# Layer 0's edge loop in groups of four steps, with one scatter matmul of 512 columns a step

### What does this kernel compute?

```python
h = silu(edge_length_embedded @ W_mlp1 / sqrt(10))      # 10 features of an edge -> 100
ew = h @ W_mlp2 / sqrt(100)                             # -> 4 x 64
wa, wb, wc, wd = ew[:, :64], ew[:, 64:128], ew[:, 128:192], ew[:, 192:]
g0, g1 = f0[edge_src], f1[edge_src]                     # 64 and 64 x 3
y0, y1 = edge_attr[:, 0], edge_attr[:, 1:4]
m0a = wa * g0 * y0[:, None]
m0b = wb * einsum('eum,em->eu', g1, y1) / sqrt(3.0)
m1a = wc[:, :, None] * g0[:, :, None] * y1[:, None, :]
m1b = wd[:, :, None] * g1 * y0[:, None, None]
s_mid = segment_sum(concatenate([m0a, m0b], axis=1), edge_dst)
v_mid = segment_sum(concatenate([m1a, m1b], axis=1), edge_dst)
```

### What does the change do?

The loop works in quads, groups of four steps, without a hardware loop. ScalarE scales the gathered rows by the edge's components as soon as they land: one activation for the four blocks times y0, and three that each scale two blocks (the scalar block into its place, a vector block into a side place `t`) by y1's components. VectorE makes four one-hot matrices in one instruction, adds the three side blocks into the dot product (two instructions a quad), and multiplies the blocks in place with the edge weights of the four steps (three instructions a quad). TensorE scatters a step by one matmul of 512 columns with the unscaled one-hot. The first MLP product is one matmul of 512 columns for four steps. Its features are no longer turned on TensorE: the setup stage writes them to DRAM, step by step, and a transfer brings 10 x 4 x 128 of them turned. The gathers take their indices directly from `srcI`.

```diff
 setup stage
+for b in range(KB):
+    sp.wait_ge(s_p10, b + 1)
+    sp.dma_start(rec10[b * P:(b + 1) * P, :, :], c10[b % 2][:, :, :]).then_inc(s_r10[b % 2], 16)
-            pe.wait_ge(s_g10, 16 * b + 16)
-            for c in range(NBAS):
-                turn(g10[:, :].rearrange("k (e c) -> k c e", c=NBAS)[:, c, :])
+            nc.scalar.activation(c10[b % 2][:, :, :], g10[:, :].rearrange("k (e c) -> k c e", c=NBAS), ACT.Copy)
...
 edge loop, SyncE
+for q in range(NQ):
+    freed(sp, s_h, q - 1)
+    sp.dma_start(a10T[q % 2][:, :, :], rec10[4 * q:4 * q + 4, :, :].rearrange("s c e -> c s e")).then_inc(s_a[q % 2], 16)
 GpSimd
-gather_rows(pool, U, G, ib, gate, table[0], s_ib, s_g, s_gt)
+for k in range(K):
+    freed(pool, s_y, k - GS + 1)
+    pool.indirect_dma_start(G[:, k % GS, :], None, table[0], ...srcI[:, k:k + 1]...)
 ScalarE
-nc.scalar.activation(hid[j % 2][:, :], pH[j % 2][:, :], ACT.Silu, scale=1 / math.sqrt(NBAS))
-for m in range(1, 4):
-    ins = nc.scalar.activation(oh[j % 4][:, m, :], one[j % 2][:, :], ACT.Copy, scale=a4S[:, m, ds(k, 1)])
+nc.scalar.activation(hid[q % 2][:, :, :], pH[:, :, :], ACT.Silu, scale=1 / math.sqrt(NBAS))
+freed(act, s_m, k - 4 * NZ + 1)
+nc.scalar.activation(zt[:, zi:zi + 4, :], g, ACT.Copy, scale=a4S[:, 0, k:k + 1])
+for m in range(3):
+    to = slice(zi + 5 + m, ti + m + 1, ti - zi - 5)
+    ins = nc.scalar.activation(zt[:, to, :], g[:, 0:m + 2:m + 1, :], ACT.Copy, scale=a4S[:, 1 + m, k:k + 1])
 VectorE
-nc.vector.tensor_scalar(one[j % 2][:, :], iota[:, :], relS[:, ds(k, 1)], None, ALU.is_equal)
-nc.vector.tensor_scalar(oh[j % 4][:, 0, :], iota[:, :], relS[:, ds(k, 1)], a4S[:, 0, ds(k, 1)], ALU.is_equal, ALU.mult)
-nc.vector.tensor_tensor(prod[j % 2][:, 0:8:7, :], w[:, 0:2, :], g[:, 0:1, :]..., ALU.mult)
-nc.vector.tensor_tensor(prod[j % 2][:, 1:7, :]..., w[:, 2:4, :]..., g[:, 1:4, :]..., ALU.mult)
+def mark(q):   # four steps' one-hots
+    nc.vector.tensor_tensor(one[q % 2][:, :, :], pI[:, :]...broadcast_to([P, 4, P]), relS[:, 4 * q:4 * q + 4]..., ALU.is_equal)
+def dots(q):
+    nc.vector.tensor_tensor(z[:, :, 4, :], t[:, :, 0, :], t[:, :, 1, :], ALU.add)
+    nc.vector.tensor_tensor(z[:, :, 4, :], z[:, :, 4, :], t[:, :, 2, :], ALU.add)
+def three(q, b, w):
+    z = z_of(q)[:, :, b:b + 3, :]
+    nc.vector.tensor_tensor(z, pE[q % 2][:, :, w, :].unsqueeze(2).broadcast_to([P, 4, 3, MUL]), z, ALU.mult)
+def pair(q):
+    z = z_of(q)[:, :, 0:5:4, :]
+    nc.vector.tensor_tensor(z, pE[q % 2][:, :, 0:2, :], z, ALU.mult)
+def period(p):
+    mark(p); add(p - 2, 3); dots(p); add(p - 1, 0); three(p, 1, 2)
+    add(p - 1, 1); three(p, 5, 3); add(p - 1, 2); pair(p)
 TensorE
-nc.tensor.matmul(m[:, 0:4, :], o[:, 0, :], p[:, 0:4, :], start=True, stop=False)
-nc.tensor.matmul(m[:, 4:6, :], o[:, 1, :], p[:, 4:8:3, :], start=False, stop=False)
-for q in range(2):
-    nc.tensor.matmul(m[:, 4, :], o[:, 2 + q, :], p[:, 5 + q, :], start=False, stop=False)
-    ins = nc.tensor.matmul(m[:, 6 + q, :], o[:, 2 + q, :], p[:, 7, :], start=False, stop=(q == 1))
+nc.tensor.matmul(pM[k % 2][:, :], one[q % 2][:, s, :], z_of(q)[:, s, :, :], start=True, stop=True)
+def period(p):
+    for s in range(4):
+        scatter(p - 1, s)
+        edge_weights(p + 1, s)
+    hidden(p + 3)
```

More of the change, by code:

```diff
@@ L69, in ps, with ps2 @@
             return view if len(shape) == 2 else view.rearrange("p (b c) -> p b c", b=shape[1])
+        def ps2(self, name, shape):
+            banks = self.enter_context(nc.psum_tensor(name + self.tag, [P, 1024], F32))
+            return banks[:, :].rearrange("p (a b c) -> p a b c", a=shape[1], b=shape[2])
         def sem(self, name):
@@ L100, in build @@
     rec, rows = dram("step_rec", [KP, 5, P]), dram("step_rows", [4, KP + 1])
+    rec10 = dram("step_a10", [KP, NBAS, P])
     base0, x1, x3 = dram("base0", [NP, D]), dram("x1", [NP, D]), dram("x3", [NP, D])
@@ L841, in build @@
             a4S = st0.sb("a4S", [P, 4, KP])
-            a10S = st0.sb("a10S", [P, NBAS, KP])
             with Stage() as st:
@@ L870, in build @@
                 g10 = st.sb("g10", [P, NBAS * P])
+                c10 = [st.sb(f"c10_{j}", [P, NBAS, P]) for j in range(2)]
                 oh4 = st.sb("oh4", [P, 2, 4, P], BF16)
@@ L881, in build @@
                 s_w1, s_w2, s_gd, s_gs, s_gw = (st.sem(n) for n in ("s_w1", "s_w2", "s_gd", "s_gs", "s_gw"))
+                s_p10 = st.sem("s_p10")
+                s_r10 = [st.sem(f"s_r10_{j}") for j in range(2)]
                 s_g4, s_g10, s_kf, s_tr, s_cp = (st.sem(n) for n in ("s_g4", "s_g10", "s_kf", "s_tr", "s_cp"))
@@ L925, in _ @@
                                          gt[:, f, :, :]).then_inc(s_w2, 16)
+                        for b in range(KB):
+                            sp.wait_ge(s_p10, b + 1)
+                            sp.dma_start(rec10[b * P:(b + 1) * P, :, :], c10[b % 2][:, :, :]).then_inc(s_r10[b % 2], 16)
+                        for j in range(2):
+                            sp.wait_ge(s_r10[j], 16 * ((KB + 1 - j) // 2))
                         sp.wait_ge(s_w2, 64)
@@ L948, in _ @@
                             if b:
-                                pool.wait_ge(s_tr, 3 * KB + 14 * (b - 1) + 4)
+                                pool.wait_ge(s_tr, 3 * KB + 4 * b)
                             pool.indirect_dma_start(g4[:, :], None, rows(a4_pad), bass.IndirectOffsetOnAxis(ap=tki[:, b:b + 1], axis=0)).then_inc(s_g4, 16)
                             if b:
-                                pool.wait_ge(s_tr, 3 * KB + 14 * b)
+                                pool.wait_ge(s_p10, b)
                             pool.indirect_dma_start(g10[:, :], None, rows(a10_pad), bass.IndirectOffsetOnAxis(ap=tki[:, b:b + 1], axis=0)).then_inc(s_g10, 16)
@@ L1064, in _ @@
                         for b in range(KB):
[L1065 to L1069, removed]
+                            for c in range(4):
+                                act.wait_ge(s_tr, count + 1)
+                                nc.scalar.activation(a4S[:, c, b * P:(b + 1) * P], pT[count % 4][:, :], ACT.Copy).then_inc(s_cp, 1)
+                                count += 1
+                            act.wait_ge(s_g10, 16 * b + 16)
+                            freed(act, s_r10[b % 2], 16 * (b // 2))
+                            nc.scalar.activation(c10[b % 2][:, :, :], g10[:, :].rearrange("k (e c) -> k c e", c=NBAS), ACT.Copy).then_inc(s_p10, 1)
                         act.wait_ge(s_deg, 1)
@@ L1187, in build @@
                 with Stage() as se:
[L1188 to L1191, removed]
+                    NQ, GS, NZ = K // 4, 8, 3
+                    G = se.sb("G", [P, GS, D])
+                    w1 = se.sb("w1", [NBAS, NHID])
                     w2s = se.sb("w2s", [NHID, D])
-                    a10 = [se.sb(f"a10_{h}", [P, P]) for h in range(2)]
@@ L1194, in build @@
[L1194 to L1206, removed]
+                    a10T = [se.sb(f"a10T{j}", [NBAS, 4, P]) for j in range(2)]
@@ new lines, in build @@
+                    hid = [se.sb(f"hid{j}", [NHID, 4, P]) for j in range(2)]
+                    one = [se.sb(f"one{j}", [P, 4, P]) for j in range(2)]
+                    zt = se.sb("zt", [P, NZ * 32 + 24, MUL])
+                    pE = [se.ps2(f"pE{j}", [P, 4, 4, MUL]) for j in range(2)]
+                    pH = se.ps("pH", [NHID, 4, P])
+                    pM = [se.ps(f"pM{j}", [P, 2 * D]) for j in range(2)]
+                    pI = se.ps("pI", [P, P])
+                    s_w, s_z, s_c, s_i, s_y, s_v, s_p = (se.sem(n) for n in ("s_w", "s_z", "s_c", "s_i", "s_y", "s_v", "s_p"))
@@ new lines, in build, with z_of, t_of @@
+                    s_h, s_hs, s_e, s_one, s_m, s_acc = (se.sem(n) for n in ("s_h", "s_hs", "s_e", "s_one", "s_m", "s_acc"))
+                    s_g = [se.sem(f"s_g{j}") for j in range(GS)]
+                    s_a = [se.sem(f"s_a{j}") for j in range(2)]
+                    def z_of(q):
+                        return zt[:, q % NZ * 32:q % NZ * 32 + 32, :].rearrange("p (s b) c -> p s b c", s=4)
+                    def t_of(q):
+                        at = NZ * 32 + q % 2 * 12
+                        return zt[:, at:at + 12, :].rearrange("p (s m) c -> p s m c", s=4)
@@ L1207, in build, with periods @@
+                    def periods(do):
+                        for p in range(-3, NQ + 2):
+                            do(p)
                     with nc.Block() as block:
@@ L1209, in _ @@
                         def _(sp):
[L1210 to L1214, removed]
+                            sp.dma_start(w1[:, :], a["L0_gnn_W_mlp1"]).then_inc(s_w, 16)
+                            for q, c in enumerate((0, 1, 3, 2)):
                                 sp.dma_start(w2s[:, q * MUL:(q + 1) * MUL], a["L0_gnn_W_mlp2"][:, c * MUL:(c + 1) * MUL]).then_inc(s_w, 16)
+                            for q in range(NQ):
+                                freed(sp, s_h, q - 1)
```

(166 more changed lines are left out.)

### What does the profiler show before the change?

One profiled execution on the slowest core, in us unless ns is written; L12 is line 12 of the kernel. 1 busy time (PEld: TensorE's weight loads), 2 busy tenths in 40 slices (PEclk: granted clock), 3 DMA queues, 4 the chain that ended last, 5 costly groups with the idle time before them and its releaser, 6 DMA issues. The chain is left out here.

```text
span 7841.7 us, 122590 instructions
## 1 busy us (share of the span) xinstructions
PE 6342.1 (81%) x30994; PEld 4708.8 (60%) x30994; DVE 5130.4 (65%) x12853; ACT 1976.9 (25%) x6402; POOL 3580.6 (46%) x4450
## 2 busy tenths in 40 slices
PE   2369999999999976878875988898787777776883
PEld 1158888888888865666663533333335655554463
DVE  4857777777777754778777355555427888886536
ACT  1035444444454433111110200000111111111132
POOL 1003333333333313777772277777207776662000
PEclk7579999999999987788887855555796777777586
DMA  2121111111111133444442233333124333332101
GB/s 84 36 84 51 52 52 51 52 52 52 51 52 52 51 116 90 114 114 112 114 114 76 66 104 103 104 103 103 54 69 117 103 102 102 101 103 79 27 6 34
DMA packets 319412, 607.90 MB, mean 78 GB/s; under 512 B 92201, under 2 KB 195565, under 8 KB 318719
## 3 DMA queue, kind: packets, MB, share of 16 engines
q0 software_dynamic: 171200, 474.81, 21.4%
q1 hardware_dynamic: 140746, 123.45, 5.1%
q10 hardware_dynamic: 7200, 6.56, 0.2%
HBM read 548.80 MB, written 62.98 MB: 78 GB/s over the span
## 5 line engine op out<-in xcount | busy, mean ns | idle before, releaser
L281 POOL DMA_INDIRECT G<-table,ib x1760 | 1698.1, 965 | 479.1 <-issue 475.6
L187 POOL DMA_INDIRECT G<-table,ib x1760 | 1681.4, 955 | 470.2 <-issue 470.2
L539 PE MATMUL pM<-G,one 128*128 128x260 f32 (+1 forms) x3520 | 1101.3, 443 | 235.9 <-DVE G L404 165.3
L216 DVE TENSOR_TENSOR acc<-acc,pM 128x512 f32 (+1 forms) x1760 | 966.4, 549 | 477.2 <-PE pM L617 473.3
L617 PE MATMUL pM<-G,one 128*128 128x256 f32 x1760 | 978.9, 665 | 150.1 <-issue 76.3
L414 DVE TENSOR_TENSOR acc<-acc,pM 128x260 f32 (+1 forms) x1760 | 757.9, 431 | 351.8 <-PE pM L539 209.0
L539 PEld LDWEIGHTS pM<-G,one 128*128 128x128 f32 x3520 | 662.3, 210 | 542.3 <-DVE acc L414 261.8
L1257 ACT ACTIVATE oh<-one,a4S 128x128 f32<-128x128 f32 x2640 | 860.1, 389 | 0.8 <-DVE one L1279 0.8
L617 PEld LDWEIGHTS pM<-G,one 128*128 128x128 f32 x1760 | 423.6, 297 | 705.0 <-DVE one L607 596.4
L1336 PE MATMUL pM<-prod,oh 128*128 128x64 f32 x3520 | 682.8, 276 | 0.0
L1291 DVE TENSOR_TENSOR prod<-pE,G 128x128 f32<-128x128 f32 x880 | 257.1, 292 | 613.6 <-PE pE L1323 610.6
(11 more groups left out here) (303 smaller groups left out, 9329.9 us busy)
## 6 DMA issues: line engine op xcount, KB each, us to landing
G<-table,ib POOLq DMA_INDIRECT x3520, 2.8
far<-step_rec SPq DMA_DIRECT2D x224, 64.0 KB
table<-row SPq DMA_DIRECT2D x100, 128.0 KB, 1.7
table<-row SPq DMA_DIRECT2D x50, 132.0 KB, 1.7
table<-row SPq DMA_DIRECT2D x50, 130.0 KB, 1.9
base<-aux SPq DMA_DIRECT2D x50, 128.0 KB, 1.8
bs<-base SPq DMA_DIRECT2D x50, 128.0 KB, 2.6
x<-xo ACTq DMA_DIRECT2D x50, 128.0 KB, 2.6
```

The source lines that it names most:

```text
L187: pool.indirect_dma_start(G[j][:, :], None, rows, bass.IndirectOffsetOnAxis(ap=ib[:, j:j + 1], axis=0)).then_inc(s_g[j], 16)
L216: nc.vector.tensor_tensor(at, at, pM[j % R][:, :], ALU.add).then_inc(s_acc, 1)
L281: pool.indirect_dma_start(G[:, par * C + j, 0:ROW], None, tab, bass.IndirectOffsetOnAxis(ap=ib[:, par * C + j:par * C + j + 1], axis=0)).t ...
L539: nc.tensor.matmul(pM[j % R][:, :], one[:, par * C + j, :], G[:, par * C + j, :], start=True, stop=True).then_inc(s_m, 1)
```

### How fast was the old version?

| | |
|---|---|
| median of three runs | 7847.41 us |
| profiled execution | 7843.44 us, span 7841.7 us |
| TensorE busy | 6342.1 us (81%) |
| VectorE busy | 5130.4 us (65%) |
| GpSimd busy | 3580.6 us (46%) |
| ScalarE busy | 1976.9 us (25%) |
| mean granted TensorE clock | 0.803 |

### Did it help?

Change in run time: -10.5%.

The changed kernel took 7028.29 us (median of eight runs, 7023.64 to 7040.15) against 7850.71 us before: a ratio of 0.8955, interval 0.8944 to 0.8965, 822 us less. The forecast was 7077 us.

What follows compares the result with a forecast made beforehand. TensorE was taken to bound the old loop, 2209 us; 220 new quads of 6.5 us (1430 us) plus 15 us of ramp save about 765, setup some 5: 7077 us. Upper end 7255 us; slower-kernel case 7925 us.

Steps and rivals of the forecast that it cites:

- VectorE's sum, 6.1 us: New edge loop, VectorE per quad: adds 2.4, mark 0.6, triples 1.74, pair 0.6, dots with wait 0.8; 6.1 us.
- The new quad: New edge loop: four steps together take 6.5 us, 1430 us for 220 quads.
- The three sums: New edge loop, work per quad: TensorE 6.0 us, VectorE 6.1 us, ScalarE 5.7 us.
- 14 units of 0.43 us: TensorE per quad: scatters, edge weights and hidden product, in units of 256 columns; 6.0 us, where four old steps took 10.0.
- ScalarE, forecast at 5.7 us: New edge loop, ScalarE: four scalings and a share of the Silu, about 1.4 us a step, 5.7 a quad.
- the step from 6.1 to 6.5 us: New quad: allowance for three engines within 10%, coupled by two buffers of pM, not overlapping perfectly; quad taken as 6.5 us.
- The mis-sized term: the old loop: Edge loop before: 880 steps of 2.51 us, 2209 us, all on the path.
- 15 us of ramp: New edge loop: 15 us added to the 1430 us of its 220 quads.
- The setup: Stage ahead of the edge loop: shorter, giving some 5 us more.
- The upper end: New edge loop: granted clock of 0.82 makes TensorE's 6.0 us a quad 7.3; 7255 us in all; no chance given.
- The slower rival: New edge loop: unrolled instructions and small feature transfers stall each quad to 10.4 us; 7925 us; no chance given.
- the main sum: Whole kernel: loop saves about 765 us with ramp counted, shorter setup some 5 more; 7077 us.

### Why was the prediction right, and where its sum was off?

- **The main cause: TensorE's scatter.** A step used to scatter by six matmuls (256, 128 and four of 64 columns, 640 in all) and now does so by one of 512. The forecast said that TensorE bounded the old loop and that one wide matmul would relieve it. Measured both ways: with the six matmuls put back into the changed kernel the time rose by 587 us, from 7028 to 7616 us; with the single matmul alone in the old kernel its loop fell by 496 of the 808 us that the whole change takes from the loop. The scatter took 1.58 us a step before and takes 0.86 us. Most of what went is not columns but narrow matmuls: in the kernel with the six put back one of 64 columns held TensorE for 0.21 us, as much as one of 128 (0.22 us), so the 128 columns that went are worth only about 0.22 of the 0.72 us.
- **The other part: the work in quads (groups of four steps) and on ScalarE.** With one scatter matmul alone the old loop stays at 2.0 us a step, with TensorE busy 992 us of 1000 and VectorE 908. The rest of the change brings it to 6.48 us for four steps: 312 us more. The same rest is worth only 235 us while the scatter has six matmuls (7850.71 against 7615.71 us), so the two parts help each other. TensorE gains from the quads too. Four old steps took it 10.16 us (below) and its own pace for a quad is now 6.40: of the 3.76 us the scatters are 4 x 0.72 = 2.88, the transposes that are gone 0.12, and the MLP products, the first of them now one matmul for four steps, the remaining 0.8. That the quads would be needed was in the forecast only as VectorE's sum, 6.1 us; it holds.
- **The new quad: forecast 6.5 us, measured 6.48.** The three sums came out: TensorE's 14 units of 0.43 us are 6.0 us; VectorE's instructions 6.1 us against a steady 6.11 with TensorE relieved; ScalarE, forecast at 5.7 us, was busy 879 us of 1000, which is 5.7 us a quad. The loop took 1442 us against 1445 forecast. But the step from 6.1 to 6.5 us rested on no working, only on the remark that three engines this close will not overlap perfectly; that it came within 0.02 us is partly luck.
- **The 0.5 us between TensorE's 6.0 and the quad has two causes that the forecast did not name.** TensorE loses nearly 0.4 us at each quad's border, around the first MLP product and the first scatter. With an addition of VectorE left out the quads took 6.40 us whatever their place: that is TensorE's floor. What holds TensorE at the border was not tested. VectorE loses 1.0 us in every fourth quad, when it loads 16 node numbers into registers: with TensorE's first MLP product cut to a quarter, its quads took 6.11 us, and 6.37 in the mean with the long ones. Where the two meet, the quad is 6.48. The forecast blamed the two buffers of `pM`; they account for 0.08 us of it: a third one brought the mean quad to TensorE's 6.40, with VectorE's long one at 7.14 as before.
- **Three engines near full at once.** This, too, the forecast had. Sparing TensorE 0.64 us a quad gave 24 us in all, sparing VectorE one addition gave 14 us, and both together gave 163 us, with a quad of 5.76 us.
- **The mis-sized term: the old loop.** The forecast was 49 us too high, 41 of them because it took the old loop for 880 steps of 2.51 us, 2209 us, from one pair of adds. The loop lasted 2250 us. Two things were left out. The features were turned on TensorE by one more matmul (`pA`) in every fourth step, and no such step lay between the two adds. The products `pH` that open a step on TensorE show it, in the kernel before:

```profile
1001.67 0.46 PE L1318 MATMUL pH<-a10T,w1p 40*100 40x128 f32 x2
...
1004.09 0.28 PE L1308 MATMUL pA<-ident,a 128*128 128x128 f32 x1
1004.30 0.46 PE L1318 MATMUL pH<-a10T,w1p 40*100 40x128 f32 x2
...
1006.82 0.46 PE L1318 MATMUL pH<-a10T,w1p 40*100 40x128 f32 x2
...
1009.33 0.46 PE L1318 MATMUL pH<-a10T,w1p 40*100 40x128 f32 x2
```

The step with the transpose took 2.63 us, the others 2.51 to 2.52; 220 times 0.12 us are 26 us. The other 15 us went at the loop's start, for which the forecast allowed 15 us of ramp in the new loop and nothing in the old. The first add began 10.6 us into the loop (571.29 us), and the next four steps took 18.0 us where four later ones took 10.2, while the granted clock was low (0.50 in 560 to 580 us).
- **The setup.** Forecast 5 us shorter, measured 2 us, at the start of the clearing of `acc` that comes ahead of the loop (537.77 to 535.89 us). The 70 transposes of the setup are gone, but the seven copies on ScalarE that replace them take 2.49 us each, and the gathers behind them wait 31.8 us in all, where they had waited 25.1 us for the transposes.
- **The clock.** The upper end, 7255 us, rested on a granted clock of 0.82, seen in a loop with TensorE 81% busy. In the new loop it was 0.50 to 580 us and 1.00 from there to its end at 2000 us, with TensorE busy in the whole window of 600 to 1600 us. The 7255 us did not come about.
- **The slower rival** (unrolled instructions and the features' transfers stall each quad to 10.4 us) did not occur: ahead of the first MLP product, which reads the features, only the weight load idles, 0.33 us a quad, put down to issue and none of it to a transfer. Its 7925 us were also not added up as the rest: with the ramp and the shorter setup of the main sum, 10.4 us a quad give 7936.

The Trainium skill ("TensorE: Matmul & The Clock Gate", section "Architectural detail: the array is 16× 32×32, not 1× 128×128") says that TensorE's queue can pull a weight load ahead of matmuls in flight. The trace agrees inside a quad: a scatter's weight load starts 0.22 us ahead of it (1013.03 against 1013.25), under the edge weights' matmul, and the two follow at 1.29 us, which is their columns' 3 units of 0.43. At the border the load and its matmul start together (1016.95), and the next matmul follows at 0.96 us and not at 0.86.

The register load was not moved in any run. That it can be hidden is shown by the two kernels without the second addition and its wait. They load as often, and none of their quads is longer by 1 us for it: 6.40 us with TensorE's products whole, 5.76 with the first one cut, where VectorE is busy 996 us of 1000. Whether the addition or the wait ahead of it exposes the load, and whether an earlier place would hide it, is not shown.

### What carries over to other kernels?

Add up each engine's time for a period from the distances between the starts of its instructions, not from their busy times. Do it over a stretch long enough to hold what comes only every few steps: here a transpose in one of four steps and a register load in one of sixteen. A narrow matmul has a floor of its own (about 0.21 us here, for 64 columns as for 128), so move scaling from the stationary to the moving operand if that lets a step scatter in one wide matmul. Where two engines are within a few per cent, relieving one gives almost nothing: here 24 and 14 us alone, 163 us together; test pairs before giving a cut up.

### What was not expected of the hardware?

- A register load of 16 values from SBUF took 1.10 us on VectorE's queue, and behind a wait on VectorE's own last result it showed as 0.91 us of idle engine, which the profile puts down to a matmul that had ended. The Trainium skill ("DMA: Bandwidth & Descriptors", section "Latency and other measured facts") gives about 600 ns as the floor of a `tensor_load`, without the memory or the number of values; the measured 1.10 us stands above it.
- fp32 matmuls of 64 and of 128 columns with a weight load of their own each held TensorE for about 0.21 us at clock 1.00, and 256 columns for 0.43 us.
- ScalarE's activation over 256 elements of a partition was busy for 0.50 us, that over 128 for 0.39 us; a step's four (640 elements) took 1.27 to 1.28 us from first start to next first start, so the 128 elements less took only 0.11 us off.
